# Expert jobs taken in pairs, with their 48-row remainders side by side in the array, and part of the shared expert moved

## The chip, the cores and the metric

The program runs on one core of a Trainium2 chip. Its time is device microseconds of one execution; runs are compared by their median. The traces are those of one profiled execution each.

## The reference, cut to what matters

A layer with an attention part and an expert part for 2 x 1024 tokens of 256 numbers. The attention part (adaptive norms, linear attention with decay, gated norm, projection) comes first. What the change touches is the expert part:

```
h2   = layernorm(x) * (1 + cb) + sb                       # 2048 tokens x 256
top4 = top_k(softmax(h2 @ gate_w.T), 4)                   # 16 experts, 4 for each token
shared = silu(h2 @ Sg.T) * (h2 @ Su.T) @ Sd.T             # hidden width 704, every token
shared *= sigmoid(h2 @ shared_gate_vec.T)
sparse = sum over the 4 experts of weight * ((silu(h2 @ Gg.T) * (h2 @ Gu.T)) @ Gd.T)   # hidden width 176
out  = x + gb * (shared + sparse)
```

All products are in float32.

## The kernel before, in words

The engines run their own instruction streams and meet at semaphores. The expert part has four stages.

Routing. VectorE counts the tokens of each expert and gives each of the 8192 choices a row in one of 79 jobs (NJ). A job is 128 rows of one expert. TensorE does shared-expert work of quarters 0 and 1 in between (a quarter is 512 tokens, SHARED_T = 4 tiles of 128; `shared_hidden`, `shared_out`).

Jobs. `job_step` of TensorE issues, for step s, four parts in this order: "x", two transposes of the gathered rows of job s; "g", the product with the gate and up weights of job s-1 (352 columns, two contraction blocks); "h", two transposes of the hidden rows of job s-2, 88 columns each; "y", the product with the down weights of job s-3, two contraction blocks of 88 rows, 256 columns. A float32 product shows as two matmul records, a transpose as one. ScalarE copies xT out of PSUM, takes the silu and copies the result rows; VectorE multiplies the hidden rows and copies their transposes. GpSimd (POOL) gathers the 128 rows of each job from HBM (`gather_job`) and scatters its result rows (`scatter_job`), with four buffers each way: gather s comes when job s-4 has been transposed, and scatter s-7 is issued behind gather s. The middle of the stage is a hardware loop of four jobs an iteration (`run_jobs`; TensorE's own stream is written out). The job's expert is read into a register, which offsets the weight address. The first hidden block of quarter 2 is issued in the second last step ("hy").

Late quarters. For quarters 2 and 3 TensorE does `shared_hidden` for six blocks of the hidden width (m = 0 to 4 of 128, m = 5 of 64, whose gate and up columns share one product) and then `shared_out` (four tiles of ten 256-column records, then 64-row remainders of two tiles at a time in rows 0 to 63 and 64 to 127). For each block ScalarE takes the silu of the gate half and copies the up half out of PSUM, and GpSimd multiplies both (`shared_mult`). `s_hid` is one buffer: quarter 3 may not be written before the down products of quarter 2 are done.

Sums. SP waits for all scatters and loads the result rows back, ten units of one tile (four rows a token) at first. VectorE prepares the residual (1/gate, x times it, added to the early shared tiles), then takes for each late quarter four pairs of tiles ("e": eight weighted additions and one product) and four tiles that end with the shared result ("o": one addition and one product). The result tiles are stored by SP.

The lines are those of the print below and of the rows.

Of the kernel before, what the change touches and what calls it, by code (L numbers as in the profile page):

```python
# [19 lines left out]
ALU = mybir.AluOpType  # L20
# [21 lines left out]
HC = I_E // 2  # L42
# [10 lines left out]
ROWS_HELD = 10  # L53
RESULTS = 4
# [11 lines left out]
def up_copies(block):  # L66

    return block - max(0, min(block, 2 * SM - 1) - SM)
# [8 lines left out]
def build(nc, x, Wq, Wk, Wv, Wo, Wg1, Wg2, norm_w, c, wmod, router_w, expert_gu, expert_d, shared_gu, shared_d,  # L77
# [5 lines left out]
    with ExitStack() as ctx, ExitStack() as attention, ExitStack() as routing:  # L83
# [131 lines left out]
        w_d = sb("w_d", [HC, E, 2, D])  # L215
# [38 lines left out]
        xg = [sb(f"xg{i}", [P, D]) for i in range(4)]  # L254
        xeT = [sb(f"xeT{i}", [P, KC, P]) for i in range(2)]
        sg = [sb(f"sg{i}", [P, I_E]) for i in range(2)]
        hid = [sb(f"hid{i}", [P, I_E]) for i in range(2)]
        hidT = [sb(f"hidT{i}", [HC, 2, P]) for i in range(2)]
        ys = [sb(f"ys{i}", [P, D]) for i in range(4)]
# [34 lines left out]
        w_e_in, ws_in, w_r_in = sem("w_e_in"), sem("ws_in"), sem("w_r_in")  # L294
        gap_done, exp_done, gate_th_done = sem("gap_done"), sem("exp_done"), sem("gate_th_done")
# [7 lines left out]
        gathered = [sem(f"gathered{i}") for i in range(4)]  # L303
# [3 lines left out]
        y_stored = [sem(f"y_stored{i}") for i in range(4)]  # L307
# [18 lines left out]
        w_d_flat = w_d[:, :, :, :].rearrange("p e c n -> p (e c n)")  # L326
# [27 lines left out]
        def run_jobs(eng, step):  # L354

            for s in range(4):
                step(0, s, "xghy"[0:s + 1])
            for u in range(4):
                step(1, u, "xghy")
            with eng.Fori(2, NJ // 4) as i:  # L360
                for u in range(4):
                    step(i, u, "xghy")
            for s in range(NJ // 4 * 4, NJ + 3):
                step(s // 4, s % 4, "xghy"[max(0, s - NJ + 1):])
# [4 lines left out]
        def _(sp):  # L369
# [43 lines left out]
            sp.dma_start(w_d[:, :, :, :], expert_d.rearrange("e (c p) n -> p e c n", p=HC)).then_inc(w_e_in, 16)  # L413
# [7 lines left out]
            for u in range(4):  # L421
                sp.wait_ge(y_stored[u], 16 * len(range(u, NJ, 4)))
# [13 lines left out]
        def _(act):  # L436
# [189 lines left out]

            def job_step(i, u, parts):
# [9 lines left out]
                if "y" in parts:  # L637
                    act.wait_ge(ye_ready, s - 2)
                    at_least(act, y_stored[(u + 1) % 4], (i + (u - 3) // 4) * 16)
                    act.copy(ys[(u + 1) % 4][:, :], bank[6 + (u + 1) % 2][:, 0:D]).then_inc(ye_done, 1)  # L640
# [20 lines left out]
            run_jobs(act, job_step)  # L661
            for q in late:
                for m in range(SM):
                    silu_shared(q, m)
                    copy_shared(q, m)

        @block.gpsimd
        def _(pool):
# [75 lines left out]
            def shared_mult(q, m):  # L744
                if m == 0:
                    at_least(pool, s_y_ready, q * SHARED_T)
# [26 lines left out]
            def gather_job(s):  # L773
                pool.indirect_dma_start(xg[s % 4][:, :], None, h2_rows,  # L774
                                        bass.IndirectOffsetOnAxis(ap=token_of[:, s:s + 1], axis=0)).then_inc(gathered[s % 4], 16)

            def scatter_job(s):
                pool.wait_ge(ye_done, s + 1)
                pool.indirect_dma_start(y_rows, bass.IndirectOffsetOnAxis(ap=choice_of[:, s:s + 1], axis=0),  # L779
                                        ys[s % 4][:, :], None).then_inc(y_stored[s % 4], 16)  # L780

            pool.wait_ge(tokens_done, 2)
            for s in range(4):
                gather_job(s)
            for s in range(4, NJ + 7):
                if s < NJ:
                    pool.wait_ge(gathered[s % 4], s // 4 * 16)
                    pool.wait_ge(xeT_ready, s - 3)
                    gather_job(s)
                if s >= 7:  # L790
                    scatter_job(s - 7)
            for q in late:
                for m in range(SM):
                    shared_mult(q, m)

        @block.vector
        def _(dve):
# [317 lines left out]
            def shared_product(m):  # L1115
                i = SM + m
                dve.wait_ge(s_silu_done, i + 1)
                if m == 0:
                    dve.wait_ge(s_y_ready, SHARED_T)
# [8 lines left out]
            for t in range(NT):  # L1128
# [5 lines left out]
                for m in PRODUCTS_BEHIND.get(t, ()):  # L1134
                    shared_product(m)
# [22 lines left out]
            def job_step(i, u, parts):  # L1158
                s = i * 4 + u
                if "g" in parts:  # L1160
                    dve.wait_ge(sg_done, s)
                    at_least(dve, hidT_ready, s - 2)
                    dve.tensor_tensor(hid[(u + 1) % 2][:, :], sg[(u + 1) % 2][:, :], bank[2 + (u + 1) % 2][:, I_E:2 * I_E],  # L1163
                                      ALU.mult).then_inc(hid_done, 1)
                if "h" in parts:
                    dve.wait_ge(hidT_ready, s - 1)
                    at_least(dve, ye_ready, s - 3)
# [581 lines left out]
```

## Time and profile before

| | us |
|---|---|
| median of 3 runs | 508.58 (508.17 to 508.63) |
| the profiled execution | 505.71 |
| its span, first to last instruction | 503.8 |
| granted TensorE clock, mean | 0.995 |
| busy: PE, PEld, DVE, ACT, POOL | 480.0, 315.0, 289.6, 205.4, 314.3 |

A record's duration of PE includes the pipeline behind the last column, so the cost of a group in a dense stream is read from the distance between starts. POOL's spans are rough. The jobs run from 241.34 to 444.15 us of the span, the late quarters from there to the end.

### The profile page before, as it was taken

Reading aid. Unit: us, or ns where it says so; the run is one execution under the profiler, and the core shown is the slowest. Engines: PE = TensorE matmul, PEld = TensorE weight load, DVE = VectorE, ACT = ScalarE, POOL = GpSimd, SP = SyncE. Lnnn points to the kernel's source line nnn. Section 1 sums busy time; section 2 is a strip of 40 time slices with the busy share of each in tenths; the row PEclk is TensorE's granted clock in tenths of the full one; section 3 lists DMA queues with packets and bytes.
Section 4 is the critical chain, followed back from the end, with each engine's and each line's share of the span. In section 5 each row is a group of like instructions: output and inputs, shape, how many; then the busy total and the mean of one; then the engine's idle time right before and its main releaser. Section 6 shows DMA issues by size and latency. Waiting matters only on the chain.

```text
span 503.8 us, 9660 instructions
## 1 busy us (share of the span) xinstructions
PE 480.0 (95%) x2775; PEld 315.0 (63%) x2775; DVE 289.6 (57%) x836; ACT 205.4 (41%) x545; POOL 314.3 (62%) x320
## 2 busy tenths in 40 slices
PE   5889999999999898998999999999999999999996
PEld 3255666666656443756677777777777766655645
DVE  1489998888898533899222222222222222289996
ACT  2356565666564244023433344333333433324030
POOL 2337999889877563000777777777777777675130
PEclk9989999999999999999999999999999999999999
DMA  8959100000000003710333333333333334249801
GB/s 274 363 162 392 38 19 12 21 14 14 20 12 21 12 18 80 134 32 0 95 105 104 105 101 101 104 105 102 100 102 105 104 104 103 88 142 354 282 27 63
DMA packets 36507, 52.11 MB, mean 103 GB/s; under 512 B 6558, under 2 KB 29998, under 8 KB 36336
## 3 DMA queue, kind: packets, MB, share of 16 engines
q1 hardware_dynamic: 27759, 28.96, 18.6%
q0 software_dynamic: 7584, 20.72, 13.3%
q10 hardware_dynamic: 1120, 1.87, 1.1%
q8 instruction: 26, 0.43, 0.4%
q14 instruction: 18, 0.14, 0.1%
HBM read 36.98 MB, written 14.56 MB: 102 GB/s over the span
## 4 chain that ended last, share of the span: by engine, by line
PE 77%; DVE 9%; issue 4%; POOL 4%; DMA 3%; SPq 2%; ACT 1%; DVEq 0%; POOLq 0%; ACTq 0%
PE score_bank L1625 18%; PE score_bank L1494 11%; PE o_bank L1643 7%; PE y_bank L1643 6%; PE x_bank L1290 4%; PE score_bank L1618 3%; PE v_bank L1304 3%; PE score_bank L1333 3%; PE y_bank L1421 2%; DVE row_hot L1131 2%; PE o_bank L1356 2%; PE x_bank L1636 2%; DVE blk_hot L1132 2%; PE v_bank L1636 2%; PE o_bank L1362 1%
## 5 line engine op out<-in xcount | busy, mean ns | idle before, releaser
L774 POOL DMA_INDIRECT xg<-h_rows,token_of x79 | 76.7, 972 | 66.5 <-DVE choice_of L1148 42.7
L1163 DVE TENSOR_TENSOR hid<-sg,score_bank 128x176 f32<-128x176 f32 x79 | 26.7, 338 | 146.7 <-ACT sg L636 146.7
L1625 PE MATMUL score_bank<-w_gu,xeT 128*128 x316 | 106.8, 461 | 0.0
L779 POOL DMA_INDIRECT y_rows<-ys,choice_of x79 | 78.0, 988 | 29.7 <-issue 19.8
L1494 PE MATMUL score_bank<-h2T,ws_gu 128*128 128x512 f32 x160 | 72.5, 597 | 1.6 <-issue 1.6
L1625 PEld LDWEIGHTS score_bank<-w_gu,xeT 128*128 128x128 f32 x316 | 53.9, 190 | 16.6
L717 POOL TENSOR_TENSOR rms<-ss_eps,half_neg 128x16 f32<-128x16 f32 x16 | 46.5, 2909 | 13.1 <-DVE ss_eps L932 12.9
L1494 PEld LDWEIGHTS score_bank<-h2T,ws_gu 128*128 128x128 f32 x160 | 29.3, 190 | 33.0 <-issue 32.8
L636 ACT ACTIVATE sg<-score_bank 128x176 f32<-128x176 f32 x79 | 25.1, 317 | 56.2 <-PE score_bank L1625 56.2
L750 POOL TENSOR_TENSOR s_hid<-s_silu,s_up 128x512 f32<-128x512 f32 (+1 forms) x18 | 28.3, 1580 | 26.3 <-ACT s_up L583 12.5
L1643 PE MATMUL o_bank<-w_d,hidT 88*128 x160 | 41.2, 380 | 0.0
L1643 PE MATMUL y_bank<-w_d,hidT 88*128 x156 | 40.2, 379 | 0.0
L893 DVE TENSOR_TENSOR probs_all<-score_bank,decay_t 128x512 f32<-128x512 f32 x64 | 39.6, 680 | 0.0
L1290 PE MATMUL x_bank<-w_qk,hT 128*128 128x512 f32 x64 | 31.8, 621 | 0.6 <-ACT hT L482 0.6
L1618 PE MATMUL score_bank<-ident,xg 128*128 128x128 f32 x158 | 30.9, 276 | 1.1 <-DMA xg<-h_rows,token_of 1.1
L699 POOL TENSOR_TENSOR rope_b<-qk,rope_t 128x256 f32<-128x256 f32 x16 | 18.3, 1142 | 21.9 <-ACT qk L491 14.9
L632 ACT COPY xeT<-score_bank 128x256 f32<-128x256 f32 x79 | 29.7, 376 | 1.8 <-PE score_bank L1618 1.1
L1304 PE MATMUL v_bank<-w_vg,hT 128*128 128x512 f32 x64 | 30.2, 595 | 0.0
L1643 PEld LDWEIGHTS o_bank<-w_d,hidT 88*128 88x128 f32 x160 | 27.2, 190 | 2.3
L1618 PEld LDWEIGHTS score_bank<-ident,xg 128*128 128x128 f32 x158 | 21.3, 141 | 11.2 <-DMA xg<-h_rows,token_of 4.0
L640 ACT COPY ys<-y_bank 128x256 f32<-128x256 f32 x39 | 14.5, 372 | 33.3 <-PE y_bank L1643 33.3
L1643 PEld LDWEIGHTS y_bank<-w_d,hidT 88*128 88x128 f32 x156 | 26.5, 190 | 2.1
(200 smaller groups left out, 863.8 us busy)
## 6 DMA issues: line engine op xcount, KB each, us to landing
w_gu<-y_rows SPq DMA_DIRECT2D x16, 512.0 KB, 6.3
w_gu<-in_expert_gu SPq DMA_DIRECT2D x1, 5632.0 KB
w_d<-in_expert_d SPq DMA_DIRECT2D x1, 2816.0 KB
h_rows<-h SPq DMA_DIRECT2D x16, 128.0 KB, 1.7
out_rows<-result SPq DMA_DIRECT2D x16, 128.0 KB, 1.7
x_all<-in_x SPq DMA_DIRECT2D x2, 640.0 KB, 9.5
ws_gu<-in_shared_gu SPq DMA_DIRECT2D x2, 640.0 KB, 7.3
xg<-h_rows,token_of POOLq DMA_INDIRECT x79
```

The costliest lines, as they stand in the source:

```text
L632: act.copy(xeT[u % 2][:, :, :], bank[u % 2][:, 0:D].rearrange("p (k t) -> p k t", k=KC)).then_inc(xeT_done, 1)
L717: pool.tensor_tensor(rms[k % B][:, :], ss_eps[k % B][:, :], half_neg[:, :], ALU.pow).then_inc(rms_done, 1)
L750: pool.tensor_tensor(s_hid[:, m, 0:n], s_silu[m % 2][:, 0:n], s_up[m % 2][:, 0:n], ALU.mult).then_inc(s_hid_done, 1)
L774: pool.indirect_dma_start(xg[s % 4][:, :], None, h2_rows, bass.IndirectOffsetOnAxis(ap=token_of[:, s:s + 1], axis=0)).then_inc(gathered[s ...
L779: pool.indirect_dma_start(y_rows, bass.IndirectOffsetOnAxis(ap=choice_of[:, s:s + 1], axis=0), ys[s % 4][:, :], None).then_inc(y_stored[s ...
L893: dve.tensor_tensor(probs[k % B][:, g], score_bank[g][:, :, :], decay_t[:, g, :, :], ALU.mult).then_inc(probs_done, 1)
L1290: last = pe.matmul(x_bank[:, :], hT[k % B][:, c, :], w_qk[:, c, :], start=(c == 0), stop=(c == KC - 1))
L1304: last = pe.matmul(v_bank[:, :], hT[k % B][:, c, :], w_vg[:, c, :], start=(c == 0), stop=(c == KC - 1))
L1494: last = pe.matmul(bank[2 * (m % 2) + g], ws_gu[:, k, g, m * P:(m + 1) * P], h2T[:, k, q * 512:(q + 1) * 512], start=(k == 0), stop=(k == ...
L1618: last = pe.transpose(bank[u % 2][:, k * P:(k + 1) * P], xg[u][:, k * P:(k + 1) * P], ident[:, :])
L1625: last = pe.matmul(bank[2 + (u + 1) % 2][:, 0:2 * I_E], xeT[(u + 1) % 2][:, k, :], w_gu_flat[:, bass.ds(e * (KC * 2 * I_E) + k * 2 * I_E, ...
L1643: last = pe.matmul(bank[6 + (u + 1) % 2][:, 0:D], hidT[(u + 1) % 2][:, h, :], w_d_flat[:, bass.ds(e * (2 * D) + h * D, D)], start=(h == 0) ...
```

## The change: what it does

- Hidden width 176 is cut in 128 + 48 and no longer in 88 + 88. An even job has its 128 first and its 48 last; an odd job has the 48 first and 128 last. Two jobs (a pair) lie in one row of `hid`, so that one transpose gives the 48 rows of the even job in partitions 0 to 47 and those of the odd one in 64 to 111. A pair takes three transposes in "h".
- "y" of a job is one contraction block of 128 rows, 256 columns. The remainders of both jobs of a pair are done behind the odd job's (`down_tails`), in two halves of 128 columns, the even job in rows 0 to 47 and the odd in 64 to 111, into different PSUM banks.
- `w_d` holds the 128-row parts of both parities; the 48-row remainders of each job's weights are loaded by SP for each job, two buffers a pair ahead (79 loads of 48 KB with an address from a register).
- ScalarE copies the result rows of a pair in the next odd step, one before and one after its xT copy.
- Eight gather and eight scatter buffers, scatter s-13 behind gather s. No hardware loop.
- Blocks 0 and 1 of quarter 2 are issued ahead of the first job, block 2 in halves in the last two steps.
- The late products are taken by VectorE, the up half straight from PSUM, at places given by `LATE_PRODUCTS`; ScalarE copies only the 64-row block's up part. GpSimd has none.
- VectorE's preparation of the residual is done in 28 pieces, one in each odd step of the jobs.

```
-            for h in range(2):
-                last = pe.matmul(bank[6 + (u + 1) % 2][:, 0:D], hidT[(u + 1) % 2][:, h, :],
-                                 w_d_flat[:, bass.ds(e * (2 * D) + h * D, D)], start=(h == 0), stop=(h == 1))
-            last.then_inc(ye_ready, 1)
+            pe.matmul(bank[6 + job % 2][:, 0:D], hidT[job % 2][:, 0, :],
+                      w_d_flat[:, bass.ds(e * D + job % 2 * (E * D), D)], start=True, stop=False)
+            if job % 2:
+                down_tails(job // 2, (0, 1), 1)
+            elif job == NJ - 1:
+                down_tails(job // 2, (0,), 0)
+    def down_tails(pair, jobs, at):
+        pe.wait_ge(w_d_tail_in[pair % 2], 16 * (pair // 2 * 2 + len(jobs)))
+        for c in range(0, D, TAIL_COLS):          # TAIL_COLS = 128
+            for j in jobs:
+                rows = slice(ROW_TILE * j, ROW_TILE * j + HT)      # ROW_TILE = 64, HT = 48
+                last = pe.matmul(bank[6 + j][:, c:c + TAIL_COLS], hidT[at][rows, 1, :], w_d_tail[pair % 2][rows, c:c + TAIL_COLS],
+                                 start=False, stop=(c == D - TAIL_COLS))
+                if c == D - TAIL_COLS:
+                    last.then_inc(ye_ready, 1)
...
+    for job in range(NJ):                          # SP
+        pair, odd = job // 2, job % 2
+        if not odd:
+            at_least(sp, ye_ready, 2 * (pair - 1))
+        expert = sp.value_load(job_expert[0:1, job:job + 1], min_val=0, max_val=E - 1)
+        sp.dma_start(w_d_tail[pair % 2][ROW_TILE * odd:ROW_TILE * odd + HT, :], ...)
...
+    if u % 2 and s_known(i) >= 4:                  # ScalarE, odd steps
+        copy_rows(i, u - 5)
     if "x" in parts:
...
+    if u % 2 and s_known(i) >= 4:
+        copy_rows(i, u - 4)
...
-    for q in late:                                 # GpSimd
-        for m in range(SM):
-            shared_mult(q, m)
...
+LATE_PRODUCTS = {(2, "e", 3): (0,), (2, "o", 0): (1,), (3, "e", 0): (2,), (3, "e", 1): (3,), (3, "e", 2): (4, 5)}
+    for m in range(AHEAD, SM):                     # VectorE, before the late sums
+        shared_product(EARLY, m)
     for q in late:
         for j, kind in enumerate(order[q]):
             m = order[q][:j].count(kind)
+            for block in LATE_PRODUCTS.get((q, kind, m), ()):
+                shared_product(SHARED_STEPS - 1, block)
```

## Rows read from the trace of the kernel before

**Rows 1.** The page: busy share of the DMA engines in 40 slices

```profile
DMA  8959100000000003710333333333333334249801
```

**Rows 2.** Busy time by stage, of 240 to 440 us: PE, PEld, DVE, ACT, POOL

```profile
240.00:440.00 200.00, 198.87 (x949) 145.10 (x948) 52.50 (x157) 79.55 (x238) 150.73 (x155) 1.00 0.33 103
```

**Rows 3.** Timeline of PE, one job step and the next's start: start us, us

```profile
300.50 0.38 PE L1618 MATMUL score_bank<-ident,xg 128*128 128x128 f32 x2
...
301.91 0.38 PE L1636 MATMUL v_bank<-ident,hid 128*88 128x128 f32 x2
302.13 1.03 PE L1643 MATMUL o_bank<-w_d,hidT 88*128 x4
302.99 0.38 PE L1618 MATMUL score_bank<-ident,xg 128*128 128x128 f32 x2
```

**Rows 4.** Timeline of PE, shared down products and their 64-row remainders

```profile
465.19 2.32 PE L1571 MATMUL y_bank<-ws_d,s_hid 128*128 128x256 f32 x10
467.44 0.48 PE L1575 MATMUL o_bank<-ws_d,s_hid 64*128 64x256 f32 x1
467.45 0.48 PE L1575 MATMUL y_bank<-ws_d,s_hid 64*128 64x256 f32 x1
...
468.07 2.43 PE L1571 MATMUL x_bank<-ws_d,s_hid 128*128 128x256 f32 x10
```

**Rows 5.** Timeline of POOL in the jobs: one gather, one scatter, the next gather

```profile
409.69 0.97 POOL L774 DMA_INDIRECT xg<-h_rows,token_of  x1 [0.30 <-issue]
410.97 0.99 POOL L779 DMA_INDIRECT y_rows<-ys,choice_of  x1 [0.30 <-ACT ys L640]
412.26 0.97 POOL L774 DMA_INDIRECT xg<-h_rows,token_of  x1 [0.30 <-issue]
```

**Rows 6.** Timeline of PE: transposes of jobs 0 and 4, a late job

```profile
241.34 0.44 PE L1618 MATMUL score_bank<-ident,xg 128*128 128x128 f32 x2
...
248.21 0.39 PE L1618 MATMUL score_bank<-ident,xg 128*128 128x128 f32 x2
...
416.04 0.44 PE L1618 MATMUL score_bank<-ident,xg 128*128 128x128 f32 x2 [0.45 <-DMA xg<-h_rows,token_of]
```

**Rows 7.** Timeline of PE from the last jobs on

```profile
436.50 1.35 PE L1625 MATMUL score_bank<-w_gu,xeT 128*128 x4
...
444.15 13.90 PE L1494 MATMUL score_bank<-h2T,ws_gu 128*128 128x512 f32 x32
...
463.03 2.32 PE L1571 MATMUL o_bank<-ws_d,s_hid 128*128 128x256 f32 x10
...
473.22 14.00 PE L1494 MATMUL score_bank<-h2T,ws_gu 128*128 128x512 f32 x32
...
489.42 2.40 PE L1571 MATMUL o_bank<-ws_d,s_hid 128*128 128x256 f32 x10 [0.48 <-issue]
```

**Rows 8.** Timeline of POOL: the last scatter and the first late products

```profile
445.40 0.97 POOL L779 DMA_INDIRECT y_rows<-ys,choice_of  x1 [0.30 <-issue]
446.38 11.55 POOL L750 TENSOR_TENSOR s_hid<-s_silu,s_up 128x512 f32<-128x512 f32 x4
```

**Rows 9.** Timeline of DVE in the late quarters

```profile
442.96 3.35 DVE L1183 RECIPROCAL gate_rec<-mod_rows 128x256 f32<-128x256 f32 x2
...
454.03 1.37 DVE L1199 SCALAR_TENSOR_TENSOR xg<-w_gu,weight,x_all 128x256 f32<-128x256 f32 x1
...
465.68 0.48 DVE L1199 SCALAR_TENSOR_TENSOR xg<-w_gu,weight,x_all 128x256 f32<-128x256 f32 x1
...
469.31 0.48 DVE L1199 SCALAR_TENSOR_TENSOR xg<-w_gu,weight,x_all 128x256 f32<-128x256 f32 x1
...
475.73 0.48 DVE L1221 SCALAR_TENSOR_TENSOR total<-x_bank,shared_gate,xg 128x256 f32<-128x256 f32 x1
...
476.58 0.48 DVE L1221 SCALAR_TENSOR_TENSOR total<-v_bank,shared_gate,xg 128x256 f32<-128x256 f32 x1
```

**Rows 10.** Timeline of DVE: two products of quarter 1, straight from PSUM

```profile
214.56 1.28 DVE L1122 TENSOR_TENSOR s_hid<-s_silu,score_bank 128x512 f32<-128x512 f32 x2 [1.02 <-issue]
```

More of the change, by code:

```diff
@@ L53 @@
 ROWS_HELD = 10
+GATHERS = 8
+SCATTERS = 8
+SCATTER_LAG = 13
+AHEAD = 2
 RESULTS = 4
@@ L214, in build @@
         acc = sb("acc", [P, EARLY * SHARED_T, D])
-        w_d = sb("w_d", [HC, E, 2, D])
+        w_d = sb("w_d", [P, PAIR, E, D])
+        w_d_tail = [sb(f"w_d_tail{i}", [P, D]) for i in range(2)]
         weight = sb("weight", [P, NT, TOPK])
@@ L294, in build @@
         w_e_in, ws_in, w_r_in = sem("w_e_in"), sem("ws_in"), sem("w_r_in")
+        w_d_tail_in = [sem(f"w_d_tail_in{i}") for i in range(2)]
         gap_done, exp_done, gate_th_done = sem("gap_done"), sem("exp_done"), sem("gate_th_done")
@@ L352, in build, with run_jobs @@
         finished = [(q - EARLY if k == "e" else q) * SHARED_T + order[q][:j].count(k) for q in late for j, k in enumerate(order[q])]
[L354 to L364, printed above, removed]
+        def run_jobs(step):
+            for s in range(NJ + 3):
+                step(s // 4, s % 4, "xghy"[max(0, s - NJ + 1):min(s, 3) + 1])
         block = ctx.enter_context(nc.Block())
@@ L1156, in _, with s_known, add, prepare @@
             link(dve.tensor_tensor(weight[:, :, :], weight_e[:, :, :], weight_rec[:, :].unsqueeze(2).to_broadcast([P, NT, TOPK]), ALU.mult))
+            for i in range(2):
+                dve.memset(hid[i][:, I_E:ODD_AT], 0.0)
+            def s_known(i):
+                return i * 4 if isinstance(i, int) else 0
+            for m in range(AHEAD):
+                shared_product(EARLY, m)
+            adds = 0
+            def add(instruction, behind=0):
+                nonlocal adds
+                adds += 1
+                instruction.then_inc(sums, 1)
+                dve.wait_ge(sums, adds - behind)
+            def prepare(n):
+                if n < 2 * B:
+                    half = slice(n % 2 * P, (n % 2 + 1) * P)
+                    add(dve.reciprocal(gate_rec[:, n // 2, half], mod_rows[n // 2][:, 3, half]))
+                elif n < 2 * B + NT:
+                    t = n - 2 * B
+                    add(dve.tensor_tensor(x_all[:, t, :], x_all[:, t, :], gate_rec[:, t // NCH, :], ALU.mult))
+                elif n < 2 * B + NT + EARLY * SHARED_T:
+                    t = n - 2 * B - NT
+                    add(dve.tensor_tensor(acc[:, t, :], acc[:, t, :], x_all[:, t, :], ALU.add))
             def job_step(i, u, parts):
@@ L1166, in job_step @@
                     dve.wait_ge(hidT_ready, s - 1)
-                    at_least(dve, ye_ready, s - 3)
-                    dve.tensor_copy(hidT[u % 2][:, :, :], bank[4 + u % 2][0:HC, 0:2 * P].rearrange("p (c t) -> p c t", c=2)).then_inc(hidT_done, 1)
-            run_jobs(dve, job_step)
-            adds, pairs, done = 0, 0, 0
-            def add(instruction, behind=0):
-                nonlocal adds
-                adds += 1
-                instruction.then_inc(sums, 1)
-                dve.wait_ge(sums, adds - behind)
-            for b in range(B):
-                add(dve.reciprocal(gate_rec[:, b, :], mod_rows[b][:, 3, :]), 1)
-            for b in range(B):
-                tiles = x_all[:, b * NCH:(b + 1) * NCH, :]
-                add(dve.tensor_tensor(tiles, tiles, gate_rec[:, b:b + 1, :].to_broadcast([P, NCH, D]), ALU.mult), 1)
-            for q in range(EARLY):
-                tiles = slice(q * SHARED_T, (q + 1) * SHARED_T)
-                add(dve.tensor_tensor(acc[:, tiles, :], acc[:, tiles, :], x_all[:, tiles, :], ALU.add))
+                    n = 2 if u % 2 or s_known(i) + u - 2 == NJ - 1 else 1
+                    dve.tensor_copy(hidT[u % 2][:, 0:n, :], bank[4 + u % 2][:, 0:n * P].rearrange("p (c t) -> p c t", c=n)).then_inc(hidT_done, 1)
+                if s >= 5 and s % 2:
+                    prepare((s - 5) // 2)
+            run_jobs(job_step)
+            pairs, done = 0, 0
             def add_rows(own, early):
@@ L1634, in job_step @@
                     at_least(pe, hidT_done, s - 3)
-                    for h in range(2):
-                        last = pe.transpose(bank[4 + u % 2][0:HC, h * P:(h + 1) * P], hid[u % 2][:, h * HC:(h + 1) * HC], ident[:, :])
+                    job = s - 2
+                    rows = hid[job // 2 % 2]
+                    at = ODD_AT + HT if job % 2 else 0
+                    last = pe.transpose(bank[4 + u % 2][:, 0:P], rows[:, at:at + P], ident[:, :])
+                    if job % 2 or job == NJ - 1:
+                        last = pe.transpose(bank[4 + u % 2][:, P:2 * P], rows[:, P:2 * P], ident[:, :])
                     last.then_inc(hidT_ready, 1)
@@ L1679, in _ @@
                 shared_down_tail(1, t)
+            for m in range(AHEAD):
+                shared_hidden(EARLY, m)
             pe.wait_ge(tokens_done, 2)
-            pe.wait_ge(w_e_in, 32)
+            pe.wait_ge(w_e_in, 48)
             for s in range(NJ + 3):
@@ L1684, in _ @@
             for q in late:
-                for m in range(1, SM):
+                for m in range(AHEAD + 1 if q == EARLY else 1, SM):
                     shared_hidden(q, m)
```

99 lines of the change are left out of this document (59 added, 40 removed).

## The prediction

> **What bounds the kernel now.** I read the table of stages first. In the jobs PE is busy for 198.87 of 200 us, DVE for 52, ACT for 80; POOL shows 151 [rows 2]. So the jobs are TensorE's, and its timeline gives their price. From the transposes of one job to those of the next pass 2.49 us: "x" and "g" 1.41, "h" 0.22, "y" 0.86 [rows 3]. That is pure streaming: "h" is two records of 128 columns, 0.11 each, "y" four of 256, 0.215 each, and no gap is left, so waits and the hardware loop cost nothing there.
>
> Then POOL, whose busy time leaves out what it needs between two instructions. From gather to gather pass 2.57 us, with a scatter 1.28 behind the gather [rows 5]. That is 0.08 more than PE's step. With four buffers PE holds POOL back at first, but POOL's lead melts, and late in the stage PE waits for a gather [rows 6]. Job 79's step starts at 436.50 where 75 steps of 2.49 from job 4 on (248.21) give 434.96: POOL costs 1.5 us today [rows 6, 7].
>
> Behind the jobs both PE and DVE are full. PE streams from 444.15 to the end of the last down products, with 0.48 idle [rows 7]. DVE starts its preparation at 442.96 and the sums at 454.03; a pair of tiles takes 3.63 (465.68 to 469.31), a tile that ends with the shared result 0.85 [rows 9]. The loads of result rows come behind the last scatter, which is issued at 445.40 [rows 8].
>
> **"y".** Before, a pair has 8 records of 256 columns, 1.72 us. After, it has 4 of those, 0.86, and 8 of 128 columns in two row tiles. Do two tiles run at once, and what does going there cost? The shared remainders show both. Their records start 0.01 apart in rows 0 to 63 and 64 to 127, so they run at once. But the ten records before them start at 465.19 and should be through at 467.34 (10 x 0.215); the tiles start at 467.44, the next full records at 468.07, and those carry 0.11 more than usual in their first duration (2.43 against 2.32). From 467.34 to 468.18 are 0.84 us, for 0.43 of streaming: 0.41 for going to tiles and back, once a trip [rows 4]. The new trip streams four times 128 columns, again 0.43, once a pair. I take 0.84, the row it is nearest to. Below: 0.43, if the trip is free. Above: 1.27, if the halves, whose weights are loaded anew for each, do not run at once (8 x 0.107 + 0.41); and 1.03 between, if each second weight load of about 0.1 is not hidden.
>
> The row shows 0.41 around two tiles. The Trainium skill, "TensorEngine Tiling (Array Packing)", Key Properties, says that a change of tiling mode drains the engine; by that rule the trip costs something each time, and the trace agrees with its 0.41. The same page's Theoretical Speedup, up to 2x for a contraction of at most 64, is the 0.43 without the trip. By the first the change of "y" gives 0.02 us a pair, by the second 0.43.
>
> So "y" gives 1.72 - 1.70 = 0.02 a pair and "h" gives one transpose of four, 0.11. A pair costs 4.85 instead of 4.98: an odd step 1.41 + 0.22 + 0.43 = 2.06, an even one 1.41 + 0.11 + 0.43 + 0.84 = 2.79.
>
> **Start.** Blocks 0 and 1 of quarter 2 are 16 records of 0.43 (32 take 13.9 [rows 7]), 6.9 us. Today four steps take 6.87 us from job 0 to job 4 [rows 6], of which 4 x 0.22 + 3 x 1.19 + 2 x 0.22 + 0.86 = 5.75 is work and 1.1 waiting for gathers and the first silu. After, job 0 starts at 248.2 with its gather long there; job 1 waits until VectorE has the second product (0.68 behind the block, some 0.75 of it a gap), later ones for nothing; and "h" and "y" are 0.1 + 0.43 less. Job 4 starts at 254.2.
>
> **Jobs.** 37.5 pairs to step 79: 254.2 + 181.9 = 436.1. The last steps: 1.84; half a block 1.72 + 0.22 + 0.43 + 0.84 = 3.21; half a block 1.72 + 0.43 + 0.84 = 2.99. PE ends the jobs at 444.2, as now (444.15), but with three blocks of quarter 2 done and not one: 6.9 us ahead.
>
> **POOL.** Eight gathers are out before job 0; later ones wait for the transposes of job s-8. Gather 13 comes behind those of job 5, at 254.2 + 2.8 and some = 257.3, and from there POOL goes at 2.58 (2.57 in rows 5, which I round up). Gather 78 is issued at 257.3 + 65 x 2.58 = 425.0 and lands some 3.7 later (issued at 412.26, waited for by PE until about 416.0 [rows 5, 6]). PE wants it at 254.2 + 37 x 4.85 = 433.7, so 5 us are left and the 1.5 us of today go. The other side: 13 scatters of 1.29 follow from 426.3, to 443.1, so the last one is set by job 78: PE 444.2, copy, scatter at 445.1, as now.
>
> **SP, ACT, the rest, at nothing.** A pair's two remainder loads may be issued when the pair two before it is done and are wanted 9.7 us later. The gather above, of 128 KB, took 3.7 from issue to landing; two such with some us for each address are still covered, and without cover each us over would hold up PE once a pair. The weights grow from 2.8 to 4.2 MB: today's load is over in slice 17 of 12.6 us (227) [rows 1], with even half as much again wanted only at 248. ACT has 2.1 us of work in 4.85; its first copy of a pair ends about 0.6 into the odd step, and PE wants the bank at 1.6, the odd step's 2.06 less its "y". DVE's 28 pieces of preparation (11.1 us in all today, 442.96 to 454.03 [rows 9]) go into a 74% idle DVE whose result is wanted over a us later.
>
> **Late.** PE from 444.2: blocks 3 to 5 of quarter 2 and block 0 of quarter 3, 12.0 us; down products 10.2 (463.03 to 473.22 [rows 7]), to 466.4. Now 473.22: 6.8 ahead. DVE: products at 0.60 [rows 10] to 454.6, three pairs to 465.5, then product 0 of quarter 3 must wait for the down products (one `s_hid`), 466.6. From here DVE is late: product, pair, product, four tiles, product, pair, product, pair, product: 5 x 0.6 + 3 x 3.63 + 4 x 0.85 = 17.3, to 483.9. PE has its blocks by 481.9 and waits 2 us. The last down products start at 484.1, not 489.42, and from there to the end it is 14.4 as now (503.8 - 489.42 [rows 7]): 498.5.
>
> **The sum.** By terms: start 0.9 (6.9 moved, 6.0 paid), pairs 0.13 x 40 = 5.2, POOL's 1.5, late idle 0.5, less 2.2 of new wait, 5.9; the walk through the stages above, with less of the first and last pairs counted, gives 5.3, which I take: span 503.8 - 5.3 = 498.5. The profiled execution took 505.71, 1.9 more than its span, so 500.4. It was 2.9 faster than the median; I carry the difference: 508.6 - 5.3 = 503.3.
>
> **Rivals.**
> - Cheap trips (0.43 to 0.7 for the remainders): the pair falls towards 4.44, PE wants gather 78 at 254.2 + 37 x 4.44 = 418.5 and gets it at 428.7. POOL is then the bound, and PE gains the 5 us in hand at most: 498 to 501. Against it speak rows 4. Chance 0.15.
> - Dear trips, the one on the other side: weight loads of 128 columns are not hidden in row tiles, at 1.03 to 1.27 a pair. It decides from 0.84 + 5.3/40 = 0.97 on. At 1.03: 40 x 0.19 = 7.6, 510.9; at 1.27: 17 more, 520. For it: no row shows 128-column halves in row tiles, and a load lasts as long as their streaming. Against it: the transposes alternate loads and 128 columns at 0.11 [rows 3]. Chance 0.17.
> - POOL slower: VectorE's new pieces with two SBUF inputs hold GpSimd up. VectorE's first addition takes 1.37 beside POOL's products and 0.48 alone [rows 8, 9], so they do hinder each other there. 24 pieces of 0.35 are 8.4 us, 3.4 more than the 5 in hand, and with the last scatters later too: 507. The Trainium skill, "SBUF — State Buffer", has an exclusive lock on a port pair that both share, and that starves descriptor writing; no row shows it for gathers. Chance 0.13.
> - The late stage eats the gain: result rows arrive after DVE's 454.6, or DVE's order makes PE wait in more places; what comes later than the 1.1 us of slack ahead of 466.6 costs one for one, 4 us make it 507. Against it: DVE loses 11.1 us of preparation in this stage and takes back 10 products, 6 us, and its first pair is begun no earlier than today (454.03). Chance 0.07.
>
> My forecast, 501 to 506, has 0.48. The range 497.5 to 510.5 holds the first, the second and the last two rivals and the near end of the dear trips. What a measurement of this kernel tells from no change is 0.2%, 1 us, so faster ends at 507.6: 0.48 and 0.15, all but a little of the last two (0.14), together 0.77; same 0.06, from their rest; slower 0.17, the dear trips.
>
> **What would show it.** In the changed trace: 4.85 us from pair to pair, 0.84 from the first to the last remainder and full records behind it; job 0 at 248.2 and job 4 near 254.2; no wait of PE for a gather; POOL 2.58 from gather to gather; no wait for the weight remainders; a 2 us wait of PE for DVE's product before the last down products. I am wrong if the remainders' trip differs (0.1 there is 4 us), or if POOL's pace falls.

## The result, and the profile after

The changed kernel took 504.41 us (median of 9 runs, 501.39 to 505.68), the kernel before 508.17 beside it (9 runs, 505.71 to 509.14). The ratio is 0.992 with a 95% interval of 0.9893 to 0.9946: 2.7 to 5.4 us faster. The prediction was 5.3 us less, 503.3.

The profiled execution took 504.56 us with a span of 502.8, only 1.0 less than before. It reaches the experts 2.3 us later, in code that both kernels share: the first gather starts at 240.45 and no longer at 238.14, and TensorE's granted clock was 0.87 from 12 to 25 us, where before it was 1.00. The other profiled runs of versions of the changed kernel have that gather anywhere between 237.81 and 240.98, so this varies from run to run, and a single trace of before cannot say whether any of it is the change's. From the first gather to the end of the span pass 262.35 us instead of 265.66, 3.3 less. Times of after stand 2.3 us late against those of before.

The page of after: busy time, and the DMA share in 40 slices, which answers to [rows 1]. Many job slices go from 3 to 4; the remainders' loads (79 of 48 KB) are what was added there.

```profile
PE 476.9 (95%) x2894; PEld 302.5 (60%) x2894; DVE 282.8 (56%) x872; ACT 201.6 (40%) x535; POOL 293.7 (58%) x308
DMA  8939200000000003700324343444433434439901
```

The table by stage of after, columns as in [rows 2] (behind the five engines: granted clock, DMA share, GB/s):

```profile
482.00:487.00 5.00, 1.30 (x4) 0.47 (x3) 4.97 (x13) 1.49 (x4) 0.00 (x0) 1.00 0.10 35
487.00:489.00 2.00, 2.00 (x6) 1.61 (x5) 2.00 (x6) 0.00 (x0) 0.00 (x0) 0.50 0.14 48
489.00:491.00 2.00, 2.00 (x7) 1.59 (x7) 1.97 (x6) 0.00 (x0) 0.00 (x0) 0.65 0.00 0
491.00:498.00 7.00, 7.00 (x34) 5.39 (x32) 4.79 (x12) 0.00 (x0) 0.00 (x0) 1.00 0.21 75
240.00:440.00 200.00, 199.37 (x1087) 135.55 (x1086) 61.62 (x194) 82.23 (x239) 149.65 (x153) 1.00 0.40 120
```

The jobs are still full (199.37 of 200 us). New behind the jobs is a stretch at 0.50 of the full clock, 1.2 GHz, right behind TensorE's idle time; the 0.65 is the mean of a stretch in which the full clock, 2.4 GHz, came back.

PE's timeline of after: the start of the jobs [rows 6], one pair with its trip [rows 3, 4], and the end [rows 7]. L1673 is "x", L1680 "g", L1693 and L1695 "h", L1702 and L1653 "y"; L1533, L1519, L1610 and L1614 are the former L1494, L1480, L1571 and L1575.

```profile
250.62 0.38 PE L1673 MATMUL score_bank<-ident,xg 128*128 128x128 f32 x2
251.63 0.44 PE L1673 MATMUL score_bank<-ident,xg 128*128 128x128 f32 x2 [0.63 <-DVE s_hid L1142]
...
256.66 0.38 PE L1673 MATMUL score_bank<-ident,xg 128*128 128x128 f32 x2
...
259.35 0.44 PE L1673 MATMUL score_bank<-ident,xg 128*128 128x128 f32 x2
...
262.97 0.60 PE L1702 MATMUL y_bank<-w_d,hidT 128*128 x2
263.50 0.37 PE L1653 MATMUL o_bank<-w_d_tail,hidT 48*128 48x128 f32 x1
263.50 0.37 PE L1653 MATMUL y_bank<-w_d_tail,hidT 48*128 48x128 f32 x1
263.71 0.27 PE L1653 MATMUL o_bank<-w_d_tail,hidT 48*128 48x128 f32 x1
263.72 0.27 PE L1653 MATMUL y_bank<-w_d_tail,hidT 48*128 48x128 f32 x1
...
264.14 0.44 PE L1673 MATMUL score_bank<-ident,xg 128*128 128x128 f32 x2
...
444.98 7.13 PE L1533 MATMUL score_bank<-h2T,ws_gu 128*128 128x512 f32 x16
...
467.29 14.00 PE L1533 MATMUL score_bank<-h2T,ws_gu 128*128 128x512 f32 x32
481.12 1.88 PE L1519 MATMUL score_bank<-h2T,ws_gu_tail 128*128 128x512 f32 x4
486.71 4.08 PE L1610 MATMUL o_bank<-ws_d,s_hid 128*128 128x256 f32 x10 [3.70 <-issue]
490.62 2.32 PE L1610 MATMUL y_bank<-ws_d,s_hid 128*128 128x256 f32 x10
```

From pair to pair pass 4.79 us (259.35 to 264.14), before 4.98 (two steps of 2.49). "y" of the odd job begins at 262.97 with 0.43 of streaming, so the trip lasts from 263.40 to some 0.06 into the next "x": 0.80. Behind the jobs all goes well until 482.84, where the last hidden block is through. Then PE waits 3.9 us, and the ten records behind the wait take 3.91 us to the next group and not 2.16.

DVE's timeline of after in the late quarters, which answers to [rows 9]:

```profile
467.49 0.69 DVE L1142 TENSOR_TENSOR s_hid<-s_silu,score_bank 128x512 f32<-128x512 f32 x1 [0.68 <-PE v_bank L1614]
...
474.88 0.48 DVE L1260 SCALAR_TENSOR_TENSOR total<-v_bank,shared_gate,xg 128x256 f32<-128x256 f32 x1
477.14 0.42 DVE L1244 TENSOR_TENSOR result<-total,mod_rows 128x256 f32<-128x256 f32 x1 [1.78 <-DMA out_rows<-result]
...
485.93 0.68 DVE L1142 TENSOR_TENSOR s_hid<-s_silu,score_bank 128x512 f32<-128x512 f32 x1
486.52 0.42 DVE L1145 TENSOR_TENSOR s_hid<-s_silu,s_up 128x256 f32<-128x256 f32 x1
```

The last two products are what PE waits for. The chain that begins at 467.49 holds a wait of 1.78 us for a store of results: there are four result buffers, and the eighth result waits for the fourth's store. The queue that carries it is SP's, here in after:

```profile
448.65 11.33 SPq L432 DMA_DIRECT2D w_gu<-y_rows  x10
460.03 1.42 SPq L441 DMA_DIRECT2D out_rows<-result  x1
461.49 1.70 SPq L432 DMA_DIRECT2D w_gu<-y_rows  x2
...
468.19 1.68 SPq L432 DMA_DIRECT2D w_gu<-y_rows  x2
471.83 28.24 SPq L441 DMA_DIRECT2D out_rows<-result  x12
```

and the same queue before the change:

```profile
447.95 10.56 SPq L419 DMA_DIRECT2D w_gu<-y_rows  x10
461.69 0.35 SPq L428 DMA_DIRECT2D out_rows<-result  x1
```

Before, SP was idle for over 3 us ahead of its first store, which took 0.35 us to issue. After, the first result is there when the ten loads are out, and the first three stores take 1.3 to 1.9 us each between the loads. The fourth is what DVE waits for. It is issued at 471.83, as soon as its result is ready (471.79), with SP idle for 2 us before it, and takes 0.35 to issue. So SP's queue does not hold it up. The transfers ahead of it are the likely cause, which no run isolates: the DMA share is 1.10 from 456 to 475 us and 0.36 from 476 to 477, and DVE gets the buffer back at 477.14, 5.3 us after the issue.

POOL's timeline of after [rows 5, 8]: two gathers early in the jobs, a scatter that is longer than the usual 0.99 with the piece of VectorE's preparation (L1202) that starts 0.04 ahead of it, the last gather, the last scatter.

```profile
263.10 0.97 POOL L797 DMA_INDIRECT xg<-h_rows,token_of  x1 [0.30 <-issue]
...
265.69 0.97 POOL L797 DMA_INDIRECT xg<-h_rows,token_of  x1 [0.31 <-issue]
...
300.34 0.41 DVE L1202 TENSOR_TENSOR x_all<-x_all,gate_rec 128x256 f32<-128x256 f32 x1
300.38 1.24 POOL L802 DMA_INDIRECT y_rows<-ys,choice_of  x1 [0.30 <-PE score_bank L1673]
...
428.21 0.97 POOL L797 DMA_INDIRECT xg<-h_rows,token_of  x1 [0.31 <-issue]
...
446.10 0.97 POOL L802 DMA_INDIRECT y_rows<-ys,choice_of  x1 [0.30 <-issue]
```

Most gathers of the jobs start 2.57 us apart. Three times the distance is 2.8, each time with one of three longer scatters in it (300.38, 334.02 and 367.63, of 1.24, 1.21 and 1.19 us), and each of these starts 0.04 to 0.09 us behind a piece of preparation with two inputs in SBUF. The mean is 2.58.

### The profile page after: what moved, and what is told of

It is laid out like the page before. It is cut to its first block, busy times and chain, and to the rows that moved or that the text cites. A ratio compares the mean times of both kernels' runs of the same rounds, so it can differ in the third digit from the quotient of the medians.

```text
span 502.8 us, 10003 instructions
## 1 busy us (share of the span) xinstructions
PE 476.9 (95%) x2894; PEld 302.5 (60%) x2894; DVE 282.8 (56%) x872; ACT 201.6 (40%) x535; POOL 293.7 (58%) x308
## 4 chain that ended last, share of the span: by engine, by line
PE 81%; DVE 9%; issue 4%; POOL 3%; ACT 1%; DMA 1%; SPq 0%; DVEq 0%; POOLq 0%
PE score_bank L1680 19%; PE score_bank L1533 12%; PE o_bank L1653 5%; PE x_bank L1329 5%; PE score_bank L1673 5%; PE o_bank L1702 3%; PE v_bank L1343 3%; PE y_bank L1702 3%; PE score_bank L1372 3%; PE y_bank L1460 2%; PE o_bank L1395 2%; DVE row_hot L1151 2%; PE o_bank L1610 2%; DVE blk_hot L1152 2%; PE o_bank L1401 1%
## 5 line engine op out<-in xcount | busy, mean ns | idle before, releaser
L1680 PE MATMUL score_bank<-w_gu,xeT 128*128 x316 | 106.7, 460 | 0.0
L1533 PE MATMUL score_bank<-h2T,ws_gu 128*128 128x512 f32 x160 | 73.1, 599 | 1.7 <-issue 1.7
L1680 PEld LDWEIGHTS score_bank<-w_gu,xeT 128*128 128x128 f32 x316 | 53.9, 191 | 16.8
L1533 PEld LDWEIGHTS score_bank<-h2T,ws_gu 128*128 128x128 f32 x160 | 29.1, 190 | 32.6 <-issue 32.0
L1329 PE MATMUL x_bank<-w_qk,hT 128*128 128x512 f32 x64 | 33.5, 651 | 0.6 <-ACT hT L495 0.6
L1673 PE MATMUL score_bank<-ident,xg 128*128 128x128 f32 x158 | 32.3, 286 | 0.6 <-DVE s_hid L1142 0.6
L647 ACT COPY ys<-o_bank 128x256 f32<-128x256 f32 x40 | 14.9, 372 | 38.5 <-PE y_bank L1653 36.2
L584 ACT ACTIVATE s_silu<-score_bank 128x512 f32<-128x512 f32 x20 | 11.9, 597 | 44.7 <-PE score_bank L1533 44.7
L1653 PEld LDWEIGHTS o_bank<-w_d_tail,hidT 48*128 48x128 f32 x160 | 20.7, 186 | 13.2 <-issue 13.2
L1653 PE MATMUL o_bank<-w_d_tail,hidT 48*128 48x128 f32 x160 | 28.3, 297 | 0.0
L1653 PE MATMUL y_bank<-w_d_tail,hidT 48*128 48x128 f32 x156 | 27.7, 298 | 0.0
L1673 PEld LDWEIGHTS score_bank<-ident,xg 128*128 128x128 f32 x158 | 19.2, 141 | 10.0 <-DVE s_hid L1142 0.9
L1702 PE MATMUL o_bank<-w_d,hidT 128*128 x80 | 23.9, 381 | 0.0
```

Source lines behind the costliest of these rows:

```text
L1329: last = pe.matmul(x_bank[:, :], hT[k % B][:, c, :], w_qk[:, c, :], start=(c == 0), stop=(c == KC - 1))
L1533: last = pe.matmul(bank[2 * (m % 2) + g], ws_gu[:, k, g, m * P:(m + 1) * P], h2T[:, k, q * 512:(q + 1) * 512], start=(k == 0), stop=(k == ...
L1653: last = pe.matmul(bank[6 + j][:, c:c + TAIL_COLS], hidT[at][rows, 1, :], w_d_tail[pair % 2][rows, c:c + TAIL_COLS], start=False, stop=(c ...
L1673: last = pe.transpose(bank[u % 2][:, k * P:(k + 1) * P], xg[s % GATHERS][:, k * P:(k + 1) * P], ident[:, :])
L1680: last = pe.matmul(bank[2 + (u + 1) % 2][:, 0:2 * I_E], xeT[(u + 1) % 2][:, k, :], w_gu_flat[:, bass.ds(e * (KC * 2 * I_E) + k * 2 * I_E, ...
L1702: pe.matmul(bank[6 + job % 2][:, 0:D], hidT[job % 2][:, 0, :], w_d_flat[:, bass.ds(e * D + job % 2 * (E * D), D)], start=True, stop=False)
```

## The experiments

Each edit is made to the changed kernel; ratios and medians are against the kernel before in the same comparison. "After" is 504.41 us, ratio 0.9893 to 0.9946.

### Where the late stage lost: result buffers and the place of product 4

```diff
-RESULTS = 4
+RESULTS = 8
...
-        result = [sb(f"result{i}", [P, D]) for i in range(RESULTS)]
+        result = ys          # the eight buffers of the jobs' result rows, free by now
```

> Eight result buffers in place of four (the scatter buffers, free by then). My theory: in the late stage of the changed kernel VectorE waits 1.8 us for a store of a result tile, this makes TensorE's wait ahead of the last down products 3.9 us in place of 2.1, and behind it the granted clock is halved for the next records (4.08 us for ten, 2.32 elsewhere). Without the store wait: TensorE waits about 2.1; if the clock then stays up, 3.5 us less than the changed kernel (500.9), if it still falls, 1.8 less (502.6). Rival: the store only waits because the DMA queues are full of result rows, and VectorE meets the same backlog at its next pair of tiles: 504.4, as the changed kernel.

Measured 500.58 us (499.35 to 502.89, 6 runs; before 507.52), ratio 0.9831 to 0.9882, apart from after's. DVE waits for no store any more. PE's timeline:

```profile
485.04 3.24 PE L1610 MATMUL o_bank<-ws_d,s_hid 128*128 128x256 f32 x10 [1.96 <-issue]
488.07 3.21 PE L1610 MATMUL y_bank<-ws_d,s_hid 128*128 128x256 f32 x10
```

What is left is a 2 us wait, as the prediction had it. But behind 2 us the clock falls too: from the first record to the remainders pass 6.17 us, as in after (486.71 to 492.88), and not 4.49.

```diff
-..., (3, "e", 1): (3,), (3, "e", 2): (4, 5)}
+..., (3, "e", 1): (3, 4), (3, "e", 2): (5,)}
```

> Product 4 of quarter 3 is taken right behind product 3, one pair of tiles earlier; nothing else. My theory: TensorE's wait of 3.9 us ahead of the last down products shrinks to about 0.3 and the clock stays up behind it, so they end 5.4 us earlier, but VectorE has only 2.9 us of idle time left behind them in the changed kernel, so the end moves by 2.9: 501.5. Rival (the last down products are not what the end waits for, VectorE is): under 1 us, 504.

Measured 501.17 us (500.38 to 503.59, 6 runs; before 507.52), ratio 0.9857 to 0.9916. This overlaps a little with after's interval; the traces are clearer, with 259.33 us from the first gather to the end of the span and not 262.35. The store wait stays (1.69 us), PE's wait is gone, and with it the half clock; the remainders start at 486.30, 4.49 us behind the first record:

```profile
481.81 2.40 PE L1610 MATMUL o_bank<-ws_d,s_hid 128*128 128x256 f32 x10
```

Both edits together:

> Both edits. My theory: the end is VectorE's then, and gains its 2.9 us of idle time and the 1.8 of the store wait: 499.7. Rival of a backlog: as with product 4 early alone, 501.5.

Measured 498.62 us (498.39 to 502.05, 6 runs; before 507.52), ratio 0.9813 to 0.9877. The same kernel, put beside another one further down:

> The kernel with eight result buffers and product 4 taken early, once more, beside the one with GpSimd's products: my theory has them equal within 0.2%, 498.6, since both keep TensorE streaming to its last down products and VectorE full behind 479; a rival has the VectorE products 2 us better, as GpSimd's hold VectorE up five times by a us in quarter 3.

Measured 500.73 us (499.25 to 500.97, 5 runs; before 507.87), ratio 0.9826 to 0.9888. The kernel is the same, and its median is 2.1 us above the first. The ratios, 0.9845 and 0.9857 in the middle, are 0.6 us apart. So medians of five or six runs that lie 2 us apart do not rank two kernels here.

### What the pairs are worth

The old cut in 88 + 88, with its transposes, its four records of 256 columns and no remainder loads, all else as after:

```diff
-                    pe.matmul(bank[6 + job % 2][:, 0:D], hidT[job % 2][:, 0, :], ..., start=True, stop=False)
-                    if job % 2:
-                        down_tails(job // 2, (0, 1), 1)
...
+                    for h in range(2):
+                        last = pe.matmul(bank[6 + (u + 1) % 2][:, 0:D], hidT[(u + 1) % 2][:, h, :],
+                                         w_d_flat[:, bass.ds(e * (2 * D) + h * D, D)], start=(h == 0), stop=(h == 1))
```

> The changed kernel with the old down products: 88 + 88 rows job by job, four transposes a pair, no remainders and no loads for them; all else as changed. My theory: a pair takes 4.98 us again and not 4.80, 40 x 0.18 = 7 us more, and everything behind it shifts: 511, so the rest of the change alone is no gain over before (508). Rival (the gain comes from the buffers, the start and the late stage, and pairs are worth nothing): 504 to 505.

Measured 510.55 us (506.33 to 511.32, 12 runs; before 507.73), ratio 1.0009 to 1.0068. A step is 2.49 us again (301.15 to 303.64). The interval lies apart from after's. So the pairs are worth some 6 us, more than the whole gain; the rest of the change by itself makes the kernel slightly slower.

### The trip to row tiles

The remainders in one record of 256 columns, not in halves:

```diff
-TAIL_COLS = D // 2
+TAIL_COLS = D
```

> The remainders in one piece of 256 columns a job in place of two halves of 128: the same streaming, half the weight loads, in the same trip into row tiles. My theory (the trip costs 0.37 whatever is done in it, and the halves' second weight loads are hidden): a pair stays at 4.80 us, 504.4. Rival (the halves' loads cost something each): 4.80 falls by up to 0.2, 8 us less in the jobs, of which POOL lets pass some 2.

Measured 505.04 us (503.3 to 507.57, 12 runs; before 507.52), ratio 0.9928 to 0.9978. The pair takes 4.79 us, the same as with halves. PE's timeline:

```profile
303.65 0.60 PE L1702 MATMUL y_bank<-w_d,hidT 128*128 x2
304.17 0.48 PE L1653 MATMUL o_bank<-w_d_tail,hidT 48*128 48x256 f32 x1
304.18 0.48 PE L1653 MATMUL y_bank<-w_d_tail,hidT 48*128 48x256 f32 x1
304.49 0.38 PE L1653 MATMUL o_bank<-w_d_tail,hidT 48*128 48x256 f32 x1
304.50 0.38 PE L1653 MATMUL y_bank<-w_d_tail,hidT 48*128 48x256 f32 x1
304.81 0.33 PE L1673 MATMUL score_bank<-ident,xg 128*128 128x128 f32 x1
```

The streaming of "y" ends at 304.08 (0.43 from 303.65). The tiles start 0.09 later, each of their two records takes 0.32 to the next start instead of 0.215, and some 0.06 lie in the next "x": about 0.36 around 0.43 of streaming, as with the halves. So the halves' additional weight loads cost nothing that shows.

Both halves of one job before the other job's:

```diff
-                for c in range(0, D, TAIL_COLS):
-                    for j in jobs:
+                for j in jobs:
+                    for c in range(0, D, TAIL_COLS):
```

> Both halves of the even job's remainder first, then both of the odd job's; before they alternate between the row tiles. Theory A (TensorE starts products in order, a tile's second waits for its first and holds up the other tile's behind it): each pair's remainders take 6 x 0.107 and not 4 x 0.107, a pair 5.01 us and not 4.80, 8 us more: 512. Rival (it picks what is free): 4.80, 504.4.

Measured 502.68 us (502.04 to 504.9, 6 runs; before 507.73), ratio 0.9877 to 0.9944: no difference from after, and a pair takes 4.81 us (301.17 to 305.98). The second tile's first record starts 0.02 us after the first tile's, ahead of the first tile's second record, though it stands behind all of the first job's in the stream:

```profile
300.51 0.37 PE L1653 MATMUL o_bank<-w_d_tail,hidT 48*128 48x128 f32 x1
300.53 0.37 PE L1653 MATMUL y_bank<-w_d_tail,hidT 48*128 48x128 f32 x1
300.73 0.27 PE L1653 MATMUL o_bank<-w_d_tail,hidT 48*128 48x128 f32 x1
```

The remainders' products left out, their loads and the waits for them kept:

```diff
-                    if job % 2:
-                        down_tails(job // 2, (0, 1), 1)
+                    if job % 2 or job == NJ - 1:
+                        pe.wait_ge(w_d_tail_in[job // 2 % 2], 16 * (job // 2 // 2 * 2 + 1 + job % 2))
...
```

> The remainders' products are left out (the loads stay), so y rows lack 48 of 176 terms; 32 us less work for TensorE. Theory A (POOL at 2.57 us a job is the next bound, and behind it the loads of result rows): gather 78 lands at about 429 to 430, TensorE gains 5 us there and waits for gathers before; the last scatter goes at about 443.6, 2.5 earlier than now, and the end comes 3 to 4 us earlier: 501. Rival (POOL can go faster when TensorE does): a pair at 4.0 us, the jobs end 30 us earlier, 475.

Measured 504.65 us (502.34 to 507.09, 10 runs; before 508.03), ratio 0.9914 to 0.996: no gain at all. PE now waits in the jobs, 8.9 us for DVE's hidden rows and 3.1 for gathers, and late in the stage a pair takes 5.10 us (425.15 to 430.25), about POOL's pace of 2 x 2.57. The last gather is at 426.48 and the last scatter at 444.40, 1.7 earlier than in after each. But the first gather is 2.64 earlier too (237.81), so that counted from there both come 0.9 us later. 32 us less work of PE did not bring the last scatter forward at all: POOL's own string had been the bound close behind PE, so a cheaper trip would bring the last scatter no earlier. PE ends its jobs at 439.05 and no longer at 444.98, 3.3 us earlier counted from the first gather, and the late stage took that back:

```profile
485.35 4.60 PE L1610 MATMUL o_bank<-ws_d,s_hid 128*128 128x256 f32 x10 [3.04 <-issue]
489.74 3.12 PE L1610 MATMUL y_bank<-ws_d,s_hid 128*128 128x256 f32 x10
```

DVE waits 2.6 us for result rows and 1.15 and 3.39 for stores there. The expected 501 was 3.6 too low; the rival's 475 is out.

### The buffers

```diff
-GATHERS = 8
-SCATTERS = 8
-SCATTER_LAG = 13
+GATHERS = 4
+SCATTERS = 4
+SCATTER_LAG = 7
```

> Four buffers each way and scatter s-7 behind gather s, as before the change. My theory: POOL needs 2.57 us a job and TensorE 2.40 now, so with a lead of four jobs POOL is the bound for more than half of the jobs: gather 7 comes at about 257, gather 78 at 257 + 71 x 2.57 = 440 and lands at 443.5, TensorE wants it at 434.3: 9 us more, 513. Rival (four buffers are enough, as they nearly were before): 504 to 506.

Measured 514.61 us (513.41 to 516.0, 6 runs; before 507.73), ratio 1.0105 to 1.0166, 10 us more than after. The waits of PE show what comes back, and the last scatter starts at 454.89 instead of 446.10:

```profile
PE score_bank L1673 <- DMA xg<-h_rows,token_of: 6.0, 13, 0.9
```

### The preparation and the late products

All 28 pieces behind the products of quarter 2, none in the jobs:

```diff
-                if s >= 5 and s % 2:
-                    prepare((s - 5) // 2)
...
+            for n in range(2 * B + NT + EARLY * SHARED_T):
+                prepare(n)
```

> The 28 pieces of VectorE's preparation are taken behind the products of quarter 2, ahead of the sums, and not in the jobs. My theory (VectorE sets the late stage from its first pair of tiles on, and the pieces hindered nobody in the jobs): 11 to 12 us later, 515 to 516. Rival 1 (TensorE sets it and VectorE has room): under 3 us. Rival 2 (the pieces slow POOL in the jobs): part comes back there, POOL's 2.57 us from gather to gather falls.

Measured 516.58 us (515.94 to 518.69, 6 runs; before 507.73), ratio 1.0142 to 1.0207, 12.2 more than after. The pieces are 15 us long in DVE's timeline, of which PE has 9.8 as a wait for DVE's next product of quarter 3:

```profile
456.37 3.91 DVE L1199 RECIPROCAL gate_rec<-mod_rows 128x128 f32<-128x128 f32 x4
460.32 7.32 DVE L1202 TENSOR_TENSOR x_all<-x_all,gate_rec 128x256 f32<-128x256 f32 x16
467.67 3.64 DVE L1205 TENSOR_TENSOR acc<-acc,x_all 128x256 f32<-128x256 f32 x8
```

This run also tests the rival of the slower POOL, since no piece lies in its jobs. All its gathers from the fourteenth on stand 2.56 to 2.58 us apart, 2.570 in the mean, as in before (2.569), and no scatter or gather in between is longer than usual. In each of the twelve profiled runs that have the pieces in the jobs 2 to 13 gathers and scatters are longer by up to 0.26 us, each of them overlaps a piece with two SBUF inputs, and together they make 0.4 to 2.0 us (0.7 in after). So the rival's mechanism is there, at less than a quarter of its 8.4 us.

The late products back on GpSimd, with ScalarE's copies of the up halves, all else as after:

```diff
+            for q in late:                                 # GpSimd
+                for m in range(AHEAD if q == EARLY else 0, SM):
+                    shared_mult(q, m)
...
-                    for block in LATE_PRODUCTS.get((q, kind, m), ()):    # VectorE
-                        shared_product(SHARED_STEPS - 1, block)
```

> The changed kernel with the late products as before the change: ScalarE copies the up halves, GpSimd multiplies (blocks 2 to 5 of quarter 2 and all of quarter 3). Theory A (moving them is worth about nothing by itself: VectorE gives up 10 products of 0.6 us and is held up by some 10 GpSimd products of about 1 us each, TensorE no longer waits for VectorE's order, and VectorE alone sets the end): 502 to 505. Rival (taking GpSimd's products from VectorE's side is what makes the late stage shorter): 508 or more.

Measured 501.39 us (499.5 to 502.15, 6 runs; before 508.03), ratio 0.985 to 0.9902: 3 us below after by the medians, the intervals overlapping slightly; from the first gather to the end of the span pass 259.9 us and not 262.35. DVE waits for stores here too (1.81 and 2.27 us), but PE no longer waits for DVE, only 0.69 us, and keeps its clock:

```profile
481.33 2.40 PE L1611 MATMUL o_bank<-ws_d,s_hid 128*128 128x256 f32 x10 [0.69 <-issue]
```

The price is in DVE's timeline of this run: a few additions beside GpSimd's products take three times their 0.48, as did the first addition of [rows 9].

```profile
476.57 1.49 DVE L1239 SCALAR_TENSOR_TENSOR xg<-w_gu,weight,xg 128x256 f32<-128x256 f32 x1
```

This version with eight result buffers as well:

> The late products on ScalarE and GpSimd as before the change (as in the run before) and eight result buffers. VectorE waited there 1.8 + 2.3 us for stores. My theory: without them VectorE is 4.1 us earlier until it meets TensorE's last down products, which allow 2.6: 501.4 - 2.6 = 498.8. Rival (the stores' wait is a backlog that comes back elsewhere): 501.

Measured 498.4 us (497.33 to 500.21, 6 runs; before 507.87), ratio 0.9794 to 0.9852: 9 us below before and, by the medians, 6 below after (5 by the ratios). No wait of DVE for a store is left, and PE's last wait is 0.46 us. Its interval overlaps with those of the version with both edits (0.9813 to 0.9877, 0.9826 to 0.9888), so which of the two is better stays open; the rival that had VectorE's products 2 us ahead finds no support.

## Why the prediction was right, and where a step was mis-sized

The total was 1.1 us off and inside the forecast's own 501 to 506. Of the gain of 5.3 us that was forecast 3.8 came by the medians. That it is so close is partly luck: the jobs were mis-sized one way and the late stage the other. Step by step, with 2.3 us taken from the times of after:

- **"y" and "h".** 4.85 was predicted for a pair and 4.80 measured, 4.98 before. The trip costs 0.80 and not 0.84; the halves cost what whole records cost (4.79 both). Both rivals on the trip are out: not free, since 0.37 lie around 0.43 of streaming, and not dear. The mean over 37 pairs is 4.80 (256.66 to 434.26), and the 0.05 make 1.9 us.
- **Start.** 6.0 us predicted from job 0 to job 4, 6.04 measured (250.62 to 256.66), with the wait for VectorE's product ahead of job 1 (0.63).
- **Jobs.** Step 79 was to start at 436.1 and does so at 436.94 - 2.3 = 434.6; the jobs end 1.5 us earlier than predicted (444.98 - 2.3 = 442.7 against 444.2). That is the trip's difference.
- **POOL.** 2.58 predicted and 2.58 measured in the mean (260.54 to 428.21, 65 gathers). The last gather is issued 0.9 later than predicted (428.21 - 2.3 = 425.9), and PE wants it 434.26 - 2.3 = 432.0, 1.7 earlier. With the prediction's 3.7 to landing some 2.3 us were in hand and not 5; PE waited for none. The last scatter, at 443.8 by this count, comes 1.3 earlier than predicted and is set by POOL's own string of scatters, not by job 78. Without the eight buffers the kernel is 10 us slower (514.61).
- **POOL slowed by VectorE.** The rival's mechanism showed and its size did not: 24 pieces were to cost 0.35 each, 8.4 us, and three cost 0.2 to 0.25, 0.7 in all; without pieces none does. The Trainium skill, "SBUF — State Buffer", section "SBUF: two separate sides", has the port pair locked by whichever of the two engines starts first. The trace agrees for additions beside GpSimd's own products (1.49 against 0.48), and for the few scatters that start right behind a piece (1.24 against 0.99); some thirty other gathers and scatters of after overlap a piece and keep their 0.97 or 0.99. Why so few are hit was not tested.
- **At nothing.** The remainders' loads caused no wait of PE in the jobs, and the preparation within the jobs is worth 12.2 us, where the prediction counted 11.1 for it before; in one piece behind the products it lasts 15.0.
- **Late.** The mis-sized term is "2.2 of new wait", the 2 us before the last down products. It measured 3.9, and the clock's fall behind it was not in the sum at all. DVE's chain was to last 17.3 us, with PE's start 0.2 behind it; it took 19.2 (467.49 to PE's start at 486.71), 1.78 of it a wait for the store of a result. The prediction went through SP's loads but not its stores. Then twenty records took 6.17 us and not 4.49, 1.7 lost, with the granted clock at 0.50 and 0.65. Against the predicted span, shifted by 2.3, after is 2.0 us late: 1.4 early from the jobs, 1.8 late by the store, 1.7 by the clock.

So the gain of the jobs was larger than predicted by 1.4 us and the late stage ate 3.5. That is the fourth rival's mechanism in part, "VectorE's order makes PE wait", at a place that it did not name; the result rows were in time. Eight result buffers take away 3.8 us by the medians. Between the two profiled executions the difference is 1.7 (502.89, the highest of that kernel's six, against 504.56), which is the store wait and no more, since the clock falls in both. The rest of the 3.8 goes with the granted clock of the executions that the medians fell on: at the same mean clock the two kernels are 1.6 us apart at 0.993 (502.2 against 500.56 and 500.59) and 2.0 at 0.997 (501.39 against 499.35).

By difference from the changed kernel: the pairs are worth 6 us, the eight buffers each way (with the scatters' later place) 10, the preparation within the jobs 12, and the late products on VectorE, as placed, lose 3 by the medians. These are not to be added, since each is measured with the others in place: with all but the pairs the kernel is 0.5 to 3.5 us slower than before.

## What to carry to other kernels

When an engine takes on work late in a kernel, walk through every wait in its chain, the stores of its own results among them: buffers that were enough for a slower consumer are not when the results come before the loads are out. An idle time of 2 us ahead of a dense TensorE stream can cost as much again in clock, so move the product that it waits for: trimming the wait to 2 us left the clock's fall as it was. When a narrow contraction is done side by side in row tiles, count one trip for each visit and bundle as much as possible into it: here the trip's 0.37 us a pair eats most of the 0.43 that the tiles save. And find the engine that is next in line before paying for more speed: with the remainders gone altogether the kernel was no faster, since POOL's pace set the last scatter and the late stage waited for stores.

## What the runs showed of the hardware that was not expected

- Behind a wait of TensorE the clock's fall does not grow evenly with the wait. From the first of the last down records to the remainders (twenty records) pass 4.49 us with no wait (481.81 to 486.30), 4.48 with 0.46 and 4.49 with 0.69. They take 6.17 with 1.96, 3.09, 3.36 and 3.70, and 6.03 with 3.52. Three runs lost more: 7.48 with 4.73 (485.86 to 493.34), 7.45 with 3.04 in the run without remainder products and 7.05 with 3.73 in the one with the late preparation. In the last two the clock had been at 0.50 within the 10 us before this wait as well. So the length of the wait alone does not give the price; no run shows a wait between 0.69 and 1.96 at this place.
- VectorE's two-input pieces lengthen some of GpSimd's gathers and scatters, by up to 0.26 us, when they overlap (300.34 and 300.38: 1.24 and not 0.99). In twelve runs with the pieces every longer one overlaps a piece; in the two without there is none.
- Two row tiles do not keep the stream's order between them. With the products in the order A, A, B, B the first record of B started 0.02 us after the first of A (300.51, 300.53) and ahead of the second of A (300.73), and the pair took no longer (4.81).
- Halves of 128 columns, each with its own weights, cost the same as one record of 256 (4.79 both ways).
- A store right behind loads on SP's queue took 1.3 to 1.9 us to issue, and 0.35 when SP had been idle for 2 or 3 us. With the DMA engines full (share 1.10) it then took 5.3 us from issue until its buffer was free; the median from issue to landing is 1.7.
